# An LSTM recurrence in which four steps share a PSUM bank and the x products are accumulated there ahead of them

## The diff under test

A half gets two banks, each used for four steps (`V`). Step u of the four has rows 8u to 8u + 7 of each strip: h's stationary operand has 8(u + 1) columns, of which those of earlier steps are zero, so earlier rows get nothing added. The bias (three bf16 parts) and the products of x, now fp16 in two parts like h (`XH`, made by POOL) with two-part weights `wx16`, are accumulated into the other bank of each half while four steps run: sixteen matmuls at a step, eight more for the bias at the first. The x part never leaves PSUM; `PX`, `XR`, `XM`, `XP`, the seeds and their waits go.

g's weights and bias are doubled, i and f are taken as a tanh of half the argument, and g, i, f so share one transpose, one sum and one tanh per half; o keeps a sigmoid of its own. `multiply` makes (t + 1) times g or c, and c is held doubled. c and the tanhs lie in SBUF, the sums in PSUM. Three products in place of two stand between the halves of h (`BETWEEN`). Ahead of the steps, ACT sums the squares of x for a scale, DVE looks through both weights, POOL doubles g's columns, and `Wx` is split into fp16 parts as well.

```diff
-EARLY = 3
+V = 4
+VB = V * B
+BETWEEN = 3
+SUMS = NC * B
+PREP = 6
...
-H_SCALE = 2.0 ** 12
-W_TOP = 2.0 ** 14
+H_SCALE = 2.0 ** 7
+W_TOP = 2.0 ** 13
...
+                self.banks = [pst(f"P{name}{i}") for i in range(2)]
+                self.at, self.gif, self.o = at, (at, at + 3 * NF), (at + 3 * NF, at + 4 * NF)
+                blocks = state[:].rearrange("p (n m) -> p n m", m=M)
+                self.tanhs = state[:].rearrange("p (n two m) -> p n two m", two=2, m=M)[:, :, 0, :]
+                self.i_f, self.g_c, self.c = self.tanhs[:, 1:3, :], blocks[:, 0:2, :], blocks[:, 1, :]
+                self.products = sbt("PR" + name, [P, 2, M])[:]
+                self.tanh_c = pst("TC" + name)[:, 0:M]
+                self.sig_o = sbt("SIGO" + name, [P, M])
...
+            def parts_of_x(x, buf, n):
+                by_step = lambda a: a.rearrange("p c (u b) -> p c u b", b=B)
+                hi, lo = parts(XH[:, buf])[:, :, :, 0, :], parts(XH[:, buf])[:, :, :, 1, :]
+                nc.gpsimd.tensor_tensor(XC[:], x, SXB[:], ALU.mult).then_inc(s["xscaled"], 1)
+                nc.gpsimd.tensor_tensor(hi, by_step(x), by_step(SXB[:]), ALU.mult).then_inc(s["xhi"], 1)
+                pool.wait_ge(s["xscaled"], n)
+                pool.wait_ge(s["xhi"], n)
+                nc.gpsimd.tensor_tensor(lo, by_step(XC[:]), hi, ALU.subtract).then_inc(s["xh"], 1)
...
+            for k in range(NC):
+                pool.wait_ge(s["amaxk"], k + 1)
+                nc.gpsimd.tensor_scalar(g_cols(stage, k), g_cols(stage, k), 2.0, None, ALU.mult).then_inc(s["dbl"], 1)
...
+            with pool.Fori(0, ROUNDS) as r:
+                for v in range(2):
+                    done = pool.snap(r * 2 + (v + 1))
+                    pool.wait_ge(s["xw"], done)
+                    pool.wait_ge(s["xh"], pool.snap(r * 2 + (v + 2)))
+                    parts_of_x(xt_ahead[:, :, bass.ds(r * UB + v * VB, VB)], v, pool.snap(r * 2 + (v + 3)))
+                    ready = pool.snap(r * U + (v * V + V + 1))
+                    pool.wait_ge(s["h_a"], ready)
+                    pool.wait_ge(s["h_b"], ready)
+                    here = xt[:, :, bass.ds(r * UB + v * VB, VB)].rearrange("p c (u b) -> p c u b", b=B)
+                    nc.gpsimd.tensor_tensor(here, here, HH[:, v].rearrange("p u (c b) -> p c u b", b=B), ALU.add).then_inc(s["xadd"], 1)
...
+            def bias_product(half, buf):
                 for j in range(NJ):
-                    last = nc.tensor.matmul(PX[Q * j:Q * j + UB, lo * Q:hi * Q], XC[:, k, :], tile_cols(wx_sb, k, j, lo, hi),
-                                            start=(n == 0), stop=(n == U - 1), skip_group_check=True)
+                    nc.tensor.matmul(half.banks[buf][Q * j:Q * (j + 1), 0:GA * Q], ONES[:], BR[:, j, half_cols(half)],
+                                     start=True, stop=False, skip_group_check=True)
...
+                    last = nc.tensor.matmul(half.banks[buf][Q * j:Q * (j + 1), 0:GA * Q], XH[:, buf, k, :],
+                                            wx16[:, k, part, j, half_cols(half)], start=False, stop=False, skip_group_check=True)
...
-                    last = nc.tensor.matmul(bank[Q * j:Q * j + 2 * B, 0:(hi - lo) * Q], H[:, u % 2, k, :],
-                                            w16[:, part, k, j, lo * Q:hi * Q], start=False,
+                rows = 2 * B * (u + 1)
+                    last = nc.tensor.matmul(half.banks[buf][Q * j:Q * j + rows, 0:GA * Q], H[:, u, k, 0:rows],
+                                            w16[:, part, k, j, half_cols(half)], start=False,
...
+            with pe.Fori(0, ROUNDS) as r:
+                for v in range(2):
+                    for u in range(V):
+                        now = pe.snap(r * U + (v * V + u + 1))
+                        pe.wait_ge(s["h_a"], now)
+                        for k, part in of_first:
+                            h_product(first, v, u, k, part)
+                        for k, part in in_between:
+                            h_product(second, v, u, k, part)
+                        pe.wait_ge(s["h_b"], now)
+                        for k, part in of_second:
+                            last = h_product(first, v, u, k, part)
+                        last.then_inc(s["gates_a"], 1)
+                        for k, part in rest + of_second:
+                            last = h_product(second, v, u, k, part)
+                        last.then_inc(s["gates_b"], 1)
+                        if u == 0:
+                            pe.wait_ge(s["xh"], pe.snap(r * 2 + (v + 2)))
+                            bias_product(first, 1 - v)
+                            bias_product(second, 1 - v)
+                        for half, k, part in x_order[4 * u:4 * u + 4]:
+                            last = x_product(half, 1 - v, k, part)
+                        if u == V - 1:
+                            last.then_inc(s["xw"], 1)
...
+                nc.scalar.activation(junk[:, n % 8, :], x_all[:, piece], ACT.Square, accum_out=sums[:, n:n + 1]).then_inc(s["sq"], 1)
...
+                    last = nc.scalar.activation(wx16[:, k, 0, j, :].rearrange("p (gc i) -> p gc i", i=Q),
+                                                tile_cols(wx_sb, k, j, 0, NG), ACT.Copy, scale=sc[:])
...
                         act.wait_ge(s["pre_a"], now)
-                        nc.scalar.activation(first.i_f, first.pre_if, ACT.Sigmoid, scale=scale).then_inc(s["if_a"], 1)
+                        nc.scalar.activation(first.tanhs, first.pre_gif.rearrange("p (n m) -> p n m", n=3), ACT.Tanh,
+                                             scale=half_scale).then_inc(s["g_a"], 1)
                         act.wait_ge(s["preo_a"], now)
-                        nc.scalar.activation(first.o, first.pre_o[:], ACT.Sigmoid, scale=scale)
+                        nc.scalar.activation(first.sig_o[:], first.pre_o, ACT.Sigmoid, scale=scale).then_inc(s["o_a"], 1)
                         act.wait_ge(s["c_a"], now)
-                        nc.scalar.activation(first.tanh_c, first.c, ACT.Tanh).then_inc(s["tc_a"], 1)
+                        nc.scalar.activation(first.tanh_c, first.c, ACT.Tanh, scale=0.5).then_inc(s["tc_a"], 1)
...
+            def multiply(half):
+                return nc.vector.scalar_tensor_tensor(half.products, half.i_f, 1.0, half.g_c, ALU.add, ALU.mult)
+
+            def new_c(half):
+                return nc.vector.scalar_tensor_tensor(half.c, half.products[:, 1, :], 0.5, half.products[:, 0, :], ALU.mult, ALU.add)
...
+            with dve.Fori(0, ROUNDS) as r:
+                for v in range(2):
+                    for u in range(V):
+                        now = dve.snap(r * U + (v * V + u + 1))
+                        if u == 0:
+                            dve.wait_ge(s["xadd"], dve.snap(r * 2 + (v + 1)))
+                        dve.wait_ge(s["gates_a"], now)
+                        transposed(first, v, first.gif).then_inc(s["tr_a"], 1)
+                        transposed(first, v, first.o).then_inc(s["to_a"], 1)
+                        dve.wait_ge(s["tr_a"], now)
+                        both_parts(first.pre_gif, u, first.gif).then_inc(s["pre_a"], 1)
+                        dve.wait_ge(s["gates_b"], now)
+                        transposed(second, v, second.gif).then_inc(s["tr_b"], 1)
+                        dve.wait_ge(s["g_a"], now)
+                        multiply(first).then_inc(s["pr_a"], 1)
+                        dve.wait_ge(s["to_a"], now)
+                        both_parts(first.pre_o, u, first.o).then_inc(s["preo_a"], 1)
+                        dve.wait_ge(s["pr_a"], now)
+                        new_c(first).then_inc(s["c_a"], 1)
+                        dve.wait_ge(s["tr_b"], now)
+                        both_parts(second.pre_gif, u, second.gif).then_inc(s["pre_b"], 1)
+                        transposed(second, v, second.o).then_inc(s["to_b"], 1)
+                        dve.wait_ge(s["o_a"], now)
+                        dve.wait_ge(s["tc_a"], now)
+                        high_h(first, u).then_inc(s["hi_a"], 1)
+                        whole_h(first, v, u).then_inc(s["hi_a"], 1)
+                        dve.wait_ge(s["g_b"], now)
+                        multiply(second).then_inc(s["pr_b"], 1)
+                        dve.wait_ge(s["to_b"], now)
+                        both_parts(second.pre_o, u, second.o).then_inc(s["preo_b"], 1)
+                        dve.wait_ge(s["hi_a"], dve.snap(r * (2 * U) + (2 * (v * V + u) + 2)))
+                        low_h(first, v, u).then_inc(s["h_a"], 1)
+                        dve.wait_ge(s["pr_b"], now)
+                        new_c(second).then_inc(s["c_b"], 1)
+                        dve.wait_ge(s["o_b"], now)
+                        dve.wait_ge(s["tc_b"], now)
+                        whole_h(second, v, u).then_inc(s["hi_b"], 1)
+                        high_h(second, u).then_inc(s["hi_b"], 1)
```

(94 more changed lines are left out.)

311 lines of the change are left out of this document (131 added, 180 removed).

## What the kernel has to compute

```python
xW = jnp.einsum('ntd,dg->ntg', x, Wx) + b
def step(carry, xw_t):
    prev_h, prev_c = carry
    a = xw_t + prev_h @ Wh
    i = jax.nn.sigmoid(a[:, :Hdim])
    f = jax.nn.sigmoid(a[:, Hdim:2 * Hdim])
    o = jax.nn.sigmoid(a[:, 2 * Hdim:3 * Hdim])
    g = jnp.tanh(a[:, 3 * Hdim:])
    next_c = f * prev_c + i * g
    next_h = o * jnp.tanh(next_c)
    return ((next_h, next_c), next_h)
```

## Where the time went without the edit

| | |
|---|---|
| three runs, median (lowest to highest) | 8657.73 us (8655.79 to 8659.25) |
| the profiled execution: its span | 8652.0 us; the runs' median lies 5.7 above it |
| busy share of the span: PE, DVE, ACT, POOL | 88%, 78%, 41%, 7% |
| mean granted clock of TensorE | 0.98 |

### One profiled run, no edit

One profiled execution on the slowest core, in us unless ns is written; L12 is line 12 of the kernel. 1 busy time (PEld: TensorE's weight loads), 2 busy tenths in 40 slices (PEclk: granted clock), 3 DMA queues, 4 the chain that ended last, 5 costly groups with the idle time before them and its releaser, 6 DMA issues. The chain is left out here.

```text
span 8652.0 us, 400132 instructions
## 1 busy us (share of the span) xinstructions
PE 7642.7 (88%) x161068; PEld 4218.0 (49%) x161068; DVE 6743.4 (78%) x44271; ACT 3536.3 (41%) x17511; POOL 569.1 (7%) x2117
## 2 busy tenths in 40 slices
PE   1899999999999999999984999999999999999998
PEld 1455555555555555555432555555555555555555
DVE  7777777777777777777677777777777777777777
ACT  4344444444444444444443444444444444444443
POOL 4000000000000000000011000000000000000000
PEclk5999999999999999999997999999999999999999
DMA  2000000000000000000001000000000000000001
GB/s 94 0 0 0 0 0 0 0 0 0 0 0 0 0 0 0 0 0 0 0 0 41 0 0 0 0 0 0 0 0 0 0 0 0 0 0 0 0 0 39
DMA packets 36420, 37.71 MB, mean 4 GB/s; under 512 B 10272, under 2 KB 26656, under 8 KB 36384
## 3 DMA queue, kind: packets, MB, share of 16 engines
q1 hardware_dynamic: 36384, 37.25, 1.3%
HBM read 28.85 MB, written 8.39 MB: 4 GB/s over the span
## 5 line engine op out<-in xcount | busy, mean ns | idle before, releaser
L371 PE MATMUL q_PA<-scratch,q_H 128*8 128x256 f16 x32768 | 1250.5, 273 | 39.2
L371 PE MATMUL p_PA<-scratch,p_H 128*8 128x256 f16 x32768 | 1251.2, 273 | 38.2
L371 PE MATMUL p_PB<-scratch,p_H 128*8 128x256 f16 x32768 | 1250.8, 273 | 0.0
L371 PE MATMUL q_PB<-scratch,q_H 128*8 128x256 f16 x32768 | 1250.2, 273 | 0.0
L555 DVE STREAM_TRANSPOSE p_GT<-p_PA 128x64 f32<-128x64 f32 (+1 forms) x3072 | 706.9, 255 | 506.3 <-PE p_PA L371 465.3
L555 DVE STREAM_TRANSPOSE q_GT<-q_PA 128x64 f32<-128x64 f32 (+1 forms) x3072 | 707.5, 255 | 504.9 <-PE q_PA L371 464.1
L371 PEld LDWEIGHTS p_PA<-scratch,p_H 128*8 128x8 f16 x32768 | 614.6, 85 | 587.2 <-DVE p_H L577 520.0
L371 PEld LDWEIGHTS q_PA<-scratch,q_H 128*8 128x8 f16 x32768 | 614.0, 85 | 588.1 <-DVE q_H L577 521.4
L371 PEld LDWEIGHTS p_PB<-scratch,p_H 128*8 128x8 f16 x32768 | 796.6, 87 | 98.7
L371 PEld LDWEIGHTS q_PB<-scratch,q_H 128*8 128x8 f16 x32768 | 796.0, 87 | 99.1
L365 PE MATMUL p_PA<-p_XP,p_SEL 128*128 128x256 bf16 x3075 | 512.5, 275 | 306.8 <-DVE p_GT L555 289.3
(11 more groups left out here) (181 smaller groups left out, 11583.5 us busy)
## 6 DMA issues: line engine op xcount, KB each, us to landing
scratch<-in_x_dram SPq DMA_DIRECT2D x8, 1024.0 KB, 5.3
out_dram<-xa SPq DMA_DIRECT2D x16, 512.0 KB, 5.9
xb<-in_L_cond_Wx_dram SPq DMA_DIRECT2D x8, 384.0 KB, 7.1
xb<-in_L_cond_Wh_dram SPq DMA_DIRECT2D x8, 384.0 KB, 7.2
xa<-in_L_cond_Wx_dram SPq DMA_DIRECT2D x8, 384.0 KB, 5.9
xa<-in_L_cond_Wh_dram SPq DMA_DIRECT2D x8, 384.0 KB, 5.9
xb<-in_L_cond_Wx_dram SPq DMA_DIRECT2D x8, 128.0 KB, 6.8
xb<-in_L_cond_Wh_dram SPq DMA_DIRECT2D x8, 128.0 KB, 7.1
```

Source lines behind the costliest of these rows:

```text
L371: last = nc.tensor.matmul(bank[Q * j:Q * j + 2 * B, 0:(hi - lo) * Q], H[:, u % 2, k, :], w16[:, part, k, j, lo * Q:hi * Q], start=False, s ...
```

## Timing with the edit

New time over old: 0.947, so faster.

The changed kernel takes 8198.42 us (median of 4 runs, 8196.36 to 8200.22) against 8657.29 us for the kernel before on the same chip (median of 4): ratio 0.947, 95% interval 0.9457 to 0.9483. It is faster by 459 us, inside the range, where the forecast was 712. In the profiled execution the span went from 8652.0 to 8197.8 us.

What follows compares the result with a forecast made beforehand. DVE's instructions up to the second multiply and the links after it were taken as the bound. 8652.0 - 2048 x 0.37 + 45 = 7939 us of span, plus 5.7 for the runs' median: 7945 us, range 7800 to 8220.

Steps and rivals of the forecast that it cites:

- The bound: In each step, DVE's instruction count up to the second half's multiply and the links after it set the time.
- the 0.33 that the prediction calls PE's idle: Kernel before, ahead of the second half's h: PE said to idle 0.33 us, so less PE work gains nothing.
- The term that failed: DVE's queue in a step: register instructions and second waits could cost 0 to 0.08 us, taken as 0.
- The second rival: POOL's instruction holds DVE's sum of g, i, f for 0.33 us once in four steps: 8115 us, chance 0.07.
- Forecast 3.48: Length of one step in us after the change, 0.37 less than 3.85, summed along DVE's chain.
- the shorter tanhs: ACT's tanh of c, now read from SBUF: taken as 0.195 us; tanh c could save 0.03.
- Bank B's transpose: Ahead of the first multiply in DVE's order: starts at 0.55, holds DVE until 0.86, fits by 0.01 us.
- The second tanh: Second half's tanh on ACT: waiting for the first half's last one costs 0 or 0.045 us; taken 0, overlapping.
- Preparation: Work ahead of the steps grows by about 23 us a pass, 45 for both (25 to 70).
- The longer chain: Unknowns in a step, above all bank B's products, at their upper ends: 3.68 us a step, 8355 us, chance 0.15.
- The clock: PE, left idle 1.1 us of each step, loses its full clock in half the steps: 9670 us, chance 0.05.

Runs made afterwards that it cites:

- e6: The changed kernel with the x products inside the steps left out, but for 4 of 64 matmuls in four steps: 8200.9 us.
- e9: The changed kernel with g transposed and summed apart from i and f again in both halves, four more DVE instructions a step: 8409.49 us.
- e1: The changed kernel with the two waits ahead of h (o's sigmoid, tanh of c) in the other order in both halves: 7917.28 us.
- e2: The changed kernel with the two waits ahead of h in the other order in the second half alone: 8063.16 us.
- e4: The changed kernel with two products instead of three between the halves of h: 8296.9 us.
- e5: The changed kernel with four products instead of three between the halves of h: 8278.37 us.
- the mends: The changed kernel with the waits ahead of h turned round in both halves and POOL's products and subtraction started later: 7885.36 us.

## Looking back

### Why the prediction came out as it did

**The bound was read rightly.** DVE's chain, not PE, sets the step: e6 takes nearly all x products away and gains nothing, and e9 adds four DVE instructions and loses 0.10. One reading under it was off: the 0.33 that the prediction calls PE's idle is that of the loads (PEld). PE itself has 0.04 there in the kernel before, between eight products for bank B that end at 2023.31 and the next at 2023.35.

The number of DVE's instructions is not all of it. By the prediction's count e9 has 22 in a step, one more than the kernel before, and yet its second multiply stands at 1.82, where it was 2.08, and its step is 3.705 against 3.850. What the shared tanh, DVE's new order and the x part each give of that no run takes apart.

**The term that failed** is "Register instructions and second waits in DVE's queue: 0 to 0.08, one issue slot; taken 0, as they can sit in the gaps". The change puts a second wait ahead of h in both halves. There is no gap there: the late signal is tanh of c itself, and each place costs 0.066. Two are 0.13 a step, above the bound, which allowed for one. e1 takes both away (281 us), e2 one (135). The kernel before has no such place on this path, as its h waits for tanh of c alone (line 569), so the 0.035 of its rows is the price of one wait. Counting the places would have made the upper end 0.13 to 0.16.

**The second rival was half right.** POOL does hold the sum of g, i, f. The Trainium skill, page "SBUF — State Buffer", section "Who interferes with whom", names such pairs, and the trace agrees: instructions with two SBUF inputs are held where POOL's product came first (sum 0.27 for 0.17), transposes from PSUM are not. The sum ends at 1717.79, just behind POOL's product (1717.74). But it comes once in eight steps rather than in four, as POOL is late enough only at the round's edge, and costs 0.113 rather than 0.33, since only 0.22 of POOL's 0.32 is left when the sum starts (1717.52), and the sum ends only 0.05 behind the product. That makes 29 us, not 170.

**Steps that held.** Forecast 3.48, measured 3.59 in the steps within a round. With 0.13 for the waits less 0.03 for the shorter tanhs, 3.58 is explained; the remaining 0.01 lies between PE and the next transpose (0.67 for 0.66). The stationary operand is wider there (0.34 for 0.32 in 16 loads), but no run shows that this is the cause. Bank B's transpose fits, at 0.54. The second tanh overlaps the first half's last one (2013.92 against an end at 2013.98). Preparation cost 52 for 45. The longer chain's place did not give way, but e4 and e5 show that it lies on the edge: one product fewer costs 0.05 a step, by bank B, and one more 0.04, by PE.

**The clock** stayed at 1.00 in the steps (PE idle for 1.16 us of each at a time), and in e6 with 1.60. In the earlier trace rows it was 0.50 behind 3.73 us of idle. The price of this rival was not added up right: 4.3 a step gives 7945 + 2048 x 0.82 = 9624 us, not 9670; nothing else rests on it.

**With the mends** the kernel takes 7885 us, 60 below the forecast of 7945. The two shorter tanhs, 0.03 a step, are 2048 x 0.03 = 61.

### What to carry to other kernels

Where a DVE instruction waits for two signals, put the wait for the one that comes last first, so that the wait which stands by itself is the one already met: here that was worth 3.4% of the time with the order of two pairs of lines. In a chain of short instructions count each such place, and look for an idle time that ends later than the instruction named as its releaser. Off-path work on POOL costs by its moment, so place it beside DVE's waits and its reads of PSUM.

### What the hardware showed that was not expected

- A second wait with the late signal costs 66 ns, nearly the spacing of DVE's short instructions (0.08 us between 2014.95 and 2015.03 in the changed kernel).
- In e4 the multiply of 16 columns behind bank B's transpose, whose tanh had ended 0.13 earlier, is recorded with 0.13 us; in the changed kernel, where it waits for that tanh, with 0.18. Of a delay of 0.10 ahead of it 0.05 a step is left. Why is open: the second half's multiply takes 0.17, though its tanh has ended as long before.
- Two instructions fewer ahead of the first tanh, a transpose and a sum, are worth 0.11 there (0.64 against 0.75) and 0.103 a step (e9). That is less than two spacings of 0.08: the one transpose of 192 columns takes 0.38, the two of e9 take 0.25 and 0.27.
